# Layer-norm moments and rows made beside the projection ahead of their task, and latents' statistics tile by tile

### Which function is being tuned?

```python
x = x + attn_a(layernorm(x))   # 16 heads share one 16-wide q = k; causal softmax; v of 256
x = x + ffn(layernorm(x))      # fp4_linear(silu(fp4_linear(x, wg)) * fp4_linear(x, wu), wd)
x = x + attn_b(layernorm(x))   # latents kv (64, RMS-normed) and q (128); 16 heads of 16 + 32 rotary
x = x + ffn(layernorm(x))      # the same weights

def layernorm(x):              # over the last axis, eps 1e-5
    return (x - mean(x)) / sqrt(var(x) + eps)
def fp4_quant_dequant(x):      # blocks of 16: scale = max|x| / 6, values rounded to the FP4 grid
    ...
```

### What was edited?

The moments and normalised rows of a feed-forward or of the first attention that follows a projection are now programmed inside that projection, at start times given in `ROWS_FF` and `ROWS_A` (tensor, start of the moments, start of the rows, step of the rows). The following task's nominal times begin earlier by as much. For the latents, the statistics of each XU tile are taken in the feed-forward's program: those of the tiles of its first part at its start, the others right after each addition; aggregation and the square root stay where they were.

```diff
@@ ff_times
-    if first:
+    if first and alone:
         pair = [1.7, 2.7]
         k0 = 4.2
         ev += [(0.0, "moments", 0), (1.15, "norm", 0)]
+    elif first:
+        pair = [0.4, 1.4]
+        k0 = 2.9
     else:
         k0 = 0.8
@@ tasks
+        LATENTS_NEXT = ("latents", (), 21.4)
+        ATT_A_NEXT = ("att_a", (), 50.0)
+        ROWS_FF, ROWS_A = [(XV, 1.2, 7.0, 0.8), (XU, 0.5, 7.0, 0.8)], (XU, 8.0, 13.0, 0.18)
-                return ([OUT_B] if old else []) + [project_group(1)] + \
+                return ([OUT_B] if old else []) + [project_group(1, True, ROWS_FF[0] if old else None)] + \
...
-                    [project_group(2)] + ([ATT_A] if new else [])
+                    [project_group(2, True, ROWS_A if new else None)] + ([ATT_A_NEXT] if new else [])
...
-                return [project_group(3)] + ([feed_forward(XU, XU_PARTS[0], True)] if new else [])
-            return [feed_forward(XU, XU_PARTS[1], False), LATENTS, project_group(0)] if new else []
+                return [project_group(3, True, ROWS_FF[1] if new else None)] + ([feed_forward(XU, XU_PARTS[0], True)] if new else [])
+            return [feed_forward(XU, XU_PARTS[1], False), LATENTS_NEXT, project_group(0)] if new else []
@@ att_a on GpSimd, TensorE, ScalarE and VectorE
+                if before:
+                    t0 -= 4.0 * k
@@ latents on TensorE, ScalarE and VectorE
+                if before:
+                    t0 -= 2.6 * k
@@ att_a on ScalarE
-                yield from side_by_side(normalise(XU, t0 + 4.3 * k, 0.5 * k), transposed(), shared())
+                norm = [] if before else [normalise(XU, t0 + 4.3 * k, 0.5 * k)]
+                yield from side_by_side(*norm, transposed(), shared())
@@ project on ScalarE (its steps are now in parts())
+                norm = [normalise(rows[0], t0 + rows[2] * k, rows[3] * k)] if rows else []
+                yield from side_by_side(parts(), *norm)
@@ moments on VectorE
-                for t in range(NT):
+                for t in range(NT) if xb is not None else ():
@@ ff_adds on VectorE
+                last_part = xb is XU and not first
+                for t in range(tiles[0]) if last_part else ():
+                    yield t0 + 0.1 * k * t
+                    chain[0].go(ve.bn_stats(ST6[:, t, :], xb[:, t, :]))
...
+                        if last_part:
+                            yield t0 + k * (t + 0.06)
+                            dve.wait_ge(d_added, i + 1)
+                            chain[0].go(ve.bn_stats(ST6[:, tiles[i], :], xb[:, tiles[i], :]))
@@ ff_chains on VectorE
+                        if i == 0 and not alone:
+                            dve.wait_ge(rlo_ready, 4)
@@ latents on VectorE
                 if before:
-                    yield t0
-                    dve.wait_ge(d_added, len(before[1][1]))
-                yield from moments(XU, t0, 4 * k)
+                    t0 -= 2.6 * k
+                    yield from moments(None, t0, 4 * k)
+                else:
+                    yield from moments(XU, t0, 4 * k)
@@ project on VectorE
-                yield from side_by_side(ropes(), content_low())
+                def moments_of(xb, start):
+                    yield t0 + start * k
+                    if xb is XV:
+                        dve.wait_ge(o_added, NT)
+                    elif rows is ROWS_A:
+                        dve.wait_ge(loaded, 16)
+                    yield from moments(xb, t0 + start * k, 5.0 * k, 1.0 if rows is ROWS_A else X_UP)
+
+                yield from side_by_side(ropes(), content_low(), *([moments_of(*rows[:2])] if rows else []))
```

More of the change, by code:

```diff
@@ L472, in build, with project_group @@
         OUT_B, LATENTS, ATT_A = ("out_b", (), 10.5), ("latents", (), 24.0), ("att_a", (), 54.0)
+        LATENTS_NEXT = ("latents", (), 21.4)
+        ATT_A_NEXT = ("att_a", (), 50.0)
         XU_PARTS, XV_PARTS = [(tuple(range(n)), tuple(range(n, NT))) for n in (XU_FIRST, XV_FIRST)]
-        def project_group(g, beside=True):
-            return ("project", (g, beside), 14.5)
+        ROWS_FF, ROWS_A = [(XV, 1.2, 7.0, 0.8), (XU, 0.5, 7.0, 0.8)], (XU, 8.0, 13.0, 0.18)
+        def project_group(g, beside=True, rows=None):
+            return ("project", (g, beside, rows), 14.5)
         def feed_forward(xb, tiles, first, alone=False):
@@ L698, in att_a, with project @@
                                          pattern=[[1, P]], channel_multiplier=-1).then_inc(acausal_done, 1)
-            def project(g, beside, t0, k, before):
+            def project(g, beside, rows, t0, k, before):
                 for n in range(4):
@@ L882, in att_a @@
             def att_a(t0, kf, before):
+                if before:
+                    t0 -= 4.0 * kf
                 def fold():
@@ L1082, in latents @@
             def latents(t0, kf, before):
+                if before:
+                    t0 -= 2.6 * kf
                 for p in range(4):
@@ L1112, in latents, with project @@
                 pe.wait_ge(qc_low, 2)
-            def project(g, beside, t0, kf, before):
+            def project(g, beside, rows, t0, kf, before):
                 yield t0
@@ L1221, in attend, with normalise @@
                                           ACT.Copy).then_inc(ot_ready, 1)
-            def normalise(xb, t0, dt, projected=False):
+            def normalise(xb, t0, dt):
                 yield t0
-                if projected:
-                    act.wait_ge(rlo_ready, 4)
                 act.wait_ge(moments_ready, 1)
@@ L1286, in ff @@
                 steps = ff_steps(xb, tiles, first, alone, t0, k, before)
-                if not first:
+                if not (first and alone):
                     return steps
-                projected = before and before[0] == "project"
-                return side_by_side(normalise(xb, t0 + 1.15 * k, 0.15 * k, projected), steps)
+                return side_by_side(normalise(xb, t0 + 1.15 * k, 0.15 * k), steps)
             def ff_steps(xb, tiles, first, alone, t0, k, before):
@@ L1336, in latent_steps, with project, parts @@
                                   ACT.Copy, scale=GKV[0:RKV, 0:1]).then_inc(kvt_ready, 1)
[L1338 to L1356, removed]
+            def project(g, beside, rows, t0, k, before):
+                def parts():
+                    yield t0 + 0.5 * k
+                    act.wait_ge(vb_psum, 1)
+                    ac.activation(VB[:, g % 2, :, :, 0:DH], B5.rearrange("p (t s d) -> p t s d", s=G, d=DH),
+                                  ACT.Copy, scale=W_DOWN).then_inc(vb_ready, 1)
+                    for u in range(8):
+                        side, c, rope = u // 4, (u % 4) // 2, u % 2 == 0
+                        cols = slice(512 * c, 512 * c + 512)
+                        yield t0 + (1 + 1.4 * u + (2.2 if rope else 1.2)) * k
+                        if rope:
+                            act.wait_ge(rope_ready, u // 2 + 1)
+                            ac.activation(RHI[side][:, cols], RT[:, 2 * (u // 2 % 2), :], ACT.Copy).then_inc(hi_ready, 1)
+                        else:
+                            act.wait_ge(pj_psum, u + 1)
+                            if beside:
+                                act.wait_ge(extras_in, 16 * 5)
+                            ac.activation(CHI[side][0:64, cols], B7[0:64, :], ACT.Copy,
+                                          scale=W_DOWN).then_inc(hi_ready, 1)
+                norm = [normalise(rows[0], t0 + rows[2] * k, rows[3] * k)] if rows else []
+                yield from side_by_side(parts(), *norm)
@@ L1505, in att_a @@
                 if before:
-                    yield t0
-                    dve.wait_ge(loaded, 16)
-                yield from moments(XU, t0, 4 * k)
-                if not before:
+                    t0 -= 4.0 * k
+                else:
+                    yield from moments(XU, t0, 4 * k)
                     dve.wait_ge(fold_psum, 2)
```

### What did one profiled run look like?

How to read it: one execution, slowest core, us unless ns; L and a number is a source line. 1 busy time by engine, 2 the same in 40 slices (tenths; PEclk the granted TensorE clock), 3 DMA queues, 4 the chain that set the end, 5 groups by cost and what they waited for, 6 DMA issues and landing times.

```text
span 4361.1 us, 59083 instructions
## 1 busy us (share of the span) xinstructions
PE 3328.3 (76%) x21180; PEld 1749.9 (40%) x21180; DVE 2758.4 (63%) x6518; ACT 1540.1 (35%) x3108; POOL 1743.2 (40%) x2542
## 2 busy tenths in 40 slices
PE   5558887778768877688777887678887778778876
PEld 3323443444434434354343444344443444434324
DVE  6844584956759465674657747486584856749437
ACT  2214333333324333233333333333333333333342
POOL 2621262633526143351544515354262633526216
PEclk7779898899879988799888988889898898979988
DMA  1022101121020210202102110112101121020200
GB/s 61 1 62 65 37 4 44 27 66 37 3 70 1 66 37 3 71 13 56 36 14 59 56 30 20 38 34 66 37 3 37 34 66 37 3 70 1 72 23 10
DMA packets 96893, 160.48 MB, mean 37 GB/s; under 512 B 13904, under 2 KB 33232, under 8 KB 95568
## 3 DMA queue, kind: packets, MB, share of 16 engines
q1 hardware_dynamic: 94704, 155.76, 14.0%
q10 hardware_dynamic: 1888, 0.84, 0.1%
HBM read 81.05 MB, written 58.72 MB: 32 GB/s over the span
## 4 chain that ended last, share of the span: by engine, by line
PE 34%; DVE 27%; POOL 14%; issue 12%; ACT 6%; DMA 5%; SPq 1%; POOLq 0%; ACTq 0%; DVEq 0%; another core or an unknown queue 0%
DVE NM L1480 8%; POOL HQ L756 4%; PE PS L1003 3%; PE PS L814 3%; PE PS L849 3%; DMA BIG<-content_parts_d 3%; PE PS L850 3%; PE PS L1138 3%; PE PS L1076 2%; POOL SC L750 2%; PE PS L944 2%; DVE ST L1386 2%; PE PS L1135 2%; PE PS L878 2%; POOL SC L706 1%
## 5 line engine op out<-in xcount | busy, mean ns | idle before, releaser
L1214 ACT ACTIVATE BIG<-PS 128x512 f32<-128x512 f32 (+3 forms) x1536 | 704.4, 489 | 1013.9 <-PE PS L850 1010.8
L1480 DVE TENSOR_REDUCE NM<-PS 128x1 f32<-128x512 f32 (+3 forms) x1536 | 799.0, 546 | 119.4 <-PE PS L835 87.2
L832 PE MATMUL PS<-BIG 128*128 128x512 f16 (+3 forms) x1536 | 485.8, 350 | 307.8 <-DVE NM L1480 228.6
L849 PE MATMUL PS<-BIG 128*128 128x512 f16 (+3 forms) x1536 | 525.6, 349 | 110.0 <-ACT BIG L1214 39.0
L1003 PE MATMUL PS<-WGU_hi,SC 128*128 128x352 f16 x2048 | 489.9, 331 | 59.6 <-DVE SC L1587 44.2
L680 POOL TENSOR_SCALAR_AFFINE_SELECT BIG<-BIG 128x512 f32<-128x512 f32 x256 | 179.4, 701 | 874.9 <-ACT BIG L1214 874.5
L850 PE MATMUL PS<-QX,KX 128*128 128x512 f16 (+3 forms) x1536 | 522.2, 347 | 0.0
L706 POOL TENSOR_TENSOR SC<-SC 128x512 f32<-128x512 f32 x128 | 161.8, 1264 | 760.3 <-DVE SC L1648 760.3
L832 PEld LDWEIGHTS PS<-BIG 128*128 128x128 f16 x1536 | 150.4, 100 | 570.1 <-DVE NM L1480 436.8
L814 PE MATMUL PS<-BIG,VB 128*32 128x512 f32 (+3 forms) x3072 | 362.0, 547 | 19.3 <-POOL BIG L680 19.1
L750 POOL TENSOR_TENSOR SC<-SC 128x352 f16<-128x352 f32 x256 | 238.2, 930 | 337.7 <-DVE SC L1424 327.9
(11 more groups left out here) (213 smaller groups left out, 6022.1 us busy)
## 6 DMA issues: line engine op xcount, KB each, us to landing
BIG<-rope_parts_d SPq DMA_DIRECT2D x192, 256.0 KB, 3.9
rope_parts_d<-SC SPq DMA_DIRECT2D x128, 256.0 KB, 2.4
BIG<-content_parts_d SPq DMA_DIRECT2D x128, 128.0 KB, 5.5
XU<-n_L_attn_a_hidden_states SPq DMA_DIRECT2D x8, 1024.0 KB, 6.4
content_parts_d<-SC SPq DMA_DIRECT2D x64, 128.0 KB, 2.6
XV<-XU SPq DMA_DIRECT2D x8, 1024.0 KB, 4.7
out_y<-XV SPq DMA_DIRECT2D x8, 1024.0 KB, 4.5
content_parts_d<-CLQ SPq DMA_DIRECT2D x32, 128.0 KB, 2.6
```

The source lines that it names most:

```text
L832: last = mm(o[:, 0:w], q[:, s, qt * P:(qt + 1) * P], kk[:, s, k0:k1], start=True, stop=not diagonal)
L849: mm(o[:, 0:q1 - q0], kk[:, s, kt * P:(kt + 1) * P], q[:, s, q0:q1], start=True, stop=False)
L1214: ac.activation(PT[:, n % 2, s, 0:q1 - q0], ring(u, kind)[:, 0:q1 - q0], ACT.Exp, scale=SCALE_B).then_inc(e_done, 1)
L1480: ve.tensor_reduce(out, o[:, 0:k1 - k0], AX.X, ALU.max, negate=True).then_inc(m_done, 1)
```

### How long did it take before?

| | |
|---|---|
| median of 3 runs | 4366.83 us (4365.11 to 4373.79) |
| the profiled execution's own time | 4363.09 us |
| its span in the trace | 4361.1 us |
| TensorE (PE) busy | 3328.3 us, 76% |
| VectorE (DVE) busy | 2758.4 us, 63% |
| GpSimd (POOL) busy | 1743.2 us, 40% |
| ScalarE (ACT) busy | 1540.1 us, 35% |
| mean granted TensorE clock | 0.876 |
| chain of waits: PE, DVE, POOL, issue, ACT | 34%, 27%, 14%, 12%, 6% |

### Did it help?

The edit hardly moved the run time (-0.36%).

| | before | after |
|---|---|---|
| median of 18 runs each, us | 4370.39 (4358.12 to 4381.43) | 4355.83 (4345.35 to 4363.15) |
| ratio, 95% interval | | 0.9964 (0.9956 to 0.9973) |
| span of the profiled execution, us | 4361.1 | 4357.0 |

The change gains 0.36%, 14.6 us, about 2 us in each of the seven overlapped rounds, where 66 us were forecast. Two parts of the profile's page of after follow: the busy sums, and the chain of waits by engine. Work on the engines is nearly what it was; VectorE is busy 22 us longer with the same 6518 instructions, and the chain holds more of GpSimd and DMA (18% and 7%, before 14% and 5%).

The account below looks back on a forecast made before the run. Bound by TensorE's fixed order where the change acts; gains of 3.8 (attention), 2.4 (latents) and 4 per feed-forward start, 14 us, less 4.5, net 9.5 a round; seven rounds, about 66 us off 4366.8: 4300 us, range 4245 to 4352.

Parts of the forecast that it names:

- Direction: Whole kernel: faster by over 0.2% at chance 0.89, within 0.2% at 0.05, slower by over 0.2% at 0.06.
- the price of the projection: In each projection, about 6 us of VectorE steps and eight activations delay rotary products and copies: 1.5 us each, 4.5 in all.
- The strongest opposing case: Each projection grows by 6 us and attention loses the rest: 4 us a round lost, about 4395 us; slower had 0.06.
- 3.8 us gained at the first attention: At the first attention, the early chain was to recover TensorE's stall of 3.83 us, counted as 3.8 us a round.
- Feed-forward starts: At both feed-forward starts, the stalls seen plus some of the side chain's 7.5 us are gained, estimated at 4 us each.
- Latents: At the latents, statistics of tiles already added go early, about seven eighths of 2.71 us: 2.4 us gained a round.

### Why was the prediction right in direction and wrong in size?

**The main cause.** The change takes a 6 us chain of statistics and square root from the start of three tasks (the feed-forward on XV, the first attention, the feed-forward on XU) and puts it into VectorE's order inside the projection ahead, which is itself a chain through VectorE. There the instructions cost most of what they saved at the tasks' starts: with them left out the kernel took 4286.8 us where the one before took 4357.4 (ratio 0.984), with them in place the ratio is 0.9964. So the gains without the price of the chains are 10.0 us in each of seven rounds, and the price is 7.7 us (54 us in all, 41 to 67). The forecast had 14.2 us of gains, rounded to 14, and 4.5 us of price. Of the 7.4 us a round that are missing, 3.2 are the price and 4.2 the gains. The gains fall short, by the traces, because in two of the phases some 3 us more of attention's steps stand behind the shorter side task at the end. By tasks the largest miss is the first attention, forecast at 2.3 us gained net and measured at 3.8 us lost. The forecast was 4300 us in a range of 4245 to 4352; measured were 4355.83 us.

**Direction.** Faster by over 0.2% was given a chance of 0.89, and the kernel is faster by 0.36% (0.27% to 0.44%). That the stalls at the tasks' starts were real is borne out: the one in front of the latents' first transpose fell from 6.28 to 4.12 us, the one in front of the first attention's from 3.83 us to none. But the sign rests on the latents and the feed-forward on XU alone; the other two parts did not shorten their phases.

**The step that failed: the price of the projection, put at 1.5 us each.** It was reasoned from VectorE's idle time (9.27 us busy of 25). That row is of the projection ahead of the first attention; around the one ahead of the feed-forward on XV VectorE is busy for 22.77 us of 35. And idle time of an engine is no room for others' work if each of its instructions is waited for. The projection goes from TensorE to VectorE's rotary products, GpSimd, ScalarE, VectorE's content step and back to TensorE; in the changed kernel a content product of TensorE stood still for 3.19 us until such a step had ended. Each statistic or square-root instruction in front of such a step delays the loop. Call the four phases of a round 0 to 3: phase 0 holds the projection ahead of the feed-forward on XV, phase 1 the one ahead of the first attention, phase 2 the one ahead of the feed-forward on XU, and phase 3 the latents. In the means of six rounds the last content step ends 5.5 us later in phase 0 (43.1 us after the phase's start, before 37.6; 41.9 in a second trace), 4.8 us later in phase 1 (29.1 and 24.3) and 3.0 us later in phase 2 (30.1 and 27.1). That is 12 to 13 us a round against 4.5 forecast. Not all of it reaches the phase's end, but what does, 7.7 us a round for the chains as a whole, is more than the 4.5 as well. The strongest opposing case put it at 6 us each, 18 in all, which is nearer to the delay of the projections and further from what reached the time.

**The term with the wrong sign: 3.8 us gained at the first attention.** Its phase became 3.8 us longer (116.0, before 112.2), and TensorE's idle time in it rose from 19.6 to 23.2 us. Three things are behind it. The first is a wait that the change moves with the chain; it was in the diff, and the prediction gives it no term: the statistics need the next batch's activations, and these land only after a store (4.91 us), a copy (4.41 us) and the load (6.29 us) that run one after the other, the first from 3.2 us after the phase's start. In the old place they had landed some 5 us earlier than they were asked for (19 us after the phase's start, the first statistic at 24.3); in the new one VectorE idled 4.66 us for them with the projection's steps behind it. With the statistics taken of tables that are already there, the phase was 113.6 us, 2.4 us shorter. The second is the chain: with it left out and the wait kept the phase was 111.6 us. So the wait costs only with the chain behind it, and the two shares do not add up to 3.8. The third is the end of the phase. With the chain left out the first transpose came 5.6 us earlier than in the kernel before, and the phase was only 0.6 us shorter, so the stall of 3.83 us in front of it was never worth 3.8 us of phase. From the first attention's last product to the phase's end it is 11.7 to 12.4 us wherever its nominal times are the new ones, and 8.4 to 9.3 us with the old ones: more of the attention steps stand behind it. With the whole part put back the phase was 112.3 us again. The timed gain of that kernel over the changed one, about 5 us, is not clear of the noise.

**Feed-forward starts, put at 4 us each.** On the XU activations the start came 4.4 us earlier and the phase was 3.6 us shorter, where 4 less 1.5 were forecast. There the input is ready when the phase begins, so four of eight statistics are done before the projection's first rotary product. But TensorE's idle time did not shrink (23.3 us, after 24.2). What fell is its busy time for the same products, from 87.3 to 82.8 us, while the granted clock of the phase rose from 0.86 to 0.89. The prediction has no term for the clock, and no kernel tells its share from that of the earlier start. On the XV activations the first block maximum came 3.5 us earlier in the mean (4.7 in a second trace), but the phase did not get shorter (176.1 and 175.0 us in two traces, before 175.2). The step left out is the phase's end. The nominal times of the side task decide where attention's last steps stand, and with the shorter task the last exponential came to stand behind the feed-forward's last copy. From the last gate and up product to the phase's end it is then 22.4 us instead of 18.4 to 20.0, in every round, and also in the kernel without the chain; with the XV part put back it is 19.1 to 20.0 again. That the changed places are what lengthens it is read from the trace; no kernel changed that order alone. Whether this part gains or loses on the whole stays open, as the timed pairs point both ways.

**Latents, put at 2.4 us.** From the last addition's end to the first transpose it is 5.0 us in the mean of six rounds, before 7.4, and the phase is 2.2 us shorter. The size came out, but not by the forecast way, and so in part by luck: the last addition itself ends 2.5 us later in its new place among the attention steps, the first transpose starts at the same time as before (63.3 us), and the phase's gain appears only in the steps after it. TensorE's busy time in the phase fell by 1.7 us (93.1, after 91.4) at a clock of 0.86 instead of 0.84; why the later steps are shorter is not shown.

**The sum, step by step.** In us a round by the phases: XU 3.6 gained (2.5 forecast), latents 2.2 gained (2.4), first attention 3.8 lost (2.3 gained), XV between 0.8 lost and 0.2 gained (2.5 gained). That is 1.1 to 2.1 us; the timed difference of 14.6 us is 2.1 a round, and the forecast, with its gains rounded to 14, had 9.5. With first attention and XV both put back the kernel took 4330.1 us where the one before took 4363.6 (ratio 0.9923, 0.9899 to 0.9946), twice the gain of the whole change.

### What carries over to other kernels?

Idle time of an in-order engine is not room: ask who waits for its next instruction, and put moved work where the engine waits for nobody in particular, or cut it into pieces no longer than the wait beside it. Before moving work forward, list the waits that move with it and the time at which each is met; work whose input is there when the stretch begins (the statistics of the feed-forward on XU) moved well, work whose input comes out of three transfers in a row did not. A stall in front of a task is worth its length only if the end of the task, and not other work, ends the stretch: 5.6 us at the first attention's start gave 0.6 us of its phase. Where a schedule is merged by nominal times, a shorter task changes the order at the end of the stretch too, so compare that end before the gain is counted.

### What did the runs show of the hardware?

The same small VectorE instructions cost more in their new place. Beside GpSimd's additions of the projection, one of 128x8 elements took 1.26 us and another 1.03 us instead of 0.17; both ended within 0.03 us of the end of the GpSimd instruction that had begun just before them.

```profile
1282.09 1.26 POOL L715 TENSOR_TENSOR SC<-SC 128x512 f32<-128x512 f32 x1 [2.59 <-DVE SC L1678]
1284.09 1.15 POOL L719 TENSOR_TENSOR SC<-SC 128x512 f16<-128x512 f32 x1 [0.74 <-ACT SC L1367]
```

In the mean of six rounds the 13 instructions from the epsilon to the last scale take 2.17 us before; in the changed kernel they take 4.14 us beside the projection ahead of the feed-forward on XV, 3.61 us ahead of the first attention and 2.17 us ahead of the feed-forward on XU. In all twelve rounds and phases with the longer time, each instruction that took over 0.25 us ended 0.02 to 0.03 us after the end of a GpSimd instruction that had begun before it. So about 3.4 us a round of the added VectorE time is waiting for GpSimd, and the chain that moved well, ahead of the feed-forward on XU, has none of it. The Trainium skill, "SBUF — State Buffer", section "SBUF: two separate sides", says that VectorE and GpSimd share a pair of ports under an exclusive lock, and that a VectorE instruction in a two-port mode, or with two SBUF inputs against a GpSimd instruction that reads SBUF, waits for a GpSimd instruction that started first until it ends. The trace agrees for the second one, which has two inputs in S: 1284.23 plus 1.03 is 1285.26, and the GpSimd instruction, which reads SC, ended at 1285.24. The first, with MV as its one tensor, ended at 1283.38, the GpSimd instruction at 1283.35; which mode it ran in no trace shows.

The granted clock changed with the order of the work, and not with the amount of TensorE's idle time. In the phase with the first part of the feed-forward on XU it was 0.86 in the mean of six rounds of the kernel before and 0.89 in the changed one, with 23.3 and 24.2 us of idle time. The same products took 87.3 and 82.8 us of busy time. What a lower clock costs is seen at the end of phase 0 in the round shown: the eighteen products of the last down projection took 2.13 us in the kernel before at a granted clock of 1.00, after a stall of 0.89 us, and 3.72 us in the changed one at 0.56, near the lower of the two levels (1.2 and 2.4 GHz), after stalls of 1.78 and 0.81 us. That is the accident of one round: in the other five the kernel before has 0.57 to 0.64 there and takes 3.3 to 3.7 us, so the longer end of phase 0 is not this.
